# Graph network, four layers on one core: 23 of 49 target blocks of the edge layer gathered by POOL instead of sorted, and the second layer's bias added by DVE

### Which function is being tuned?

```python
edge_index = jnp.stack([src, dst])     # 206250 edges of 6250 nodes, sorted by dst, 64 features
x = _layernorm(x + _L0_gnn_ref(...))   # two graph convolutions: sums of x[src] by dst
x = _layernorm(x + _L1_gnn_ref(...))   # two weighted means of neighbours
x = _layernorm(x + _L2_gnn_ref(...))   # sums by src
x = _layernorm(x + _L3_gnn_ref(...))
...
def _L3_gnn_ref(x, edge_index, W1, b1, W2, b2):
    i, j = edge_index[0], edge_index[1]
    x_i, x_j = x[i], x[j]
    edge_feat = jnp.concatenate([x_i, x_j - x_i], axis=-1)
    h = jax.nn.relu(edge_feat @ W1 + b1)
    messages = jax.nn.relu(h @ W2 + b2)          # one message for every edge
    out = jax.ops.segment_sum(messages, j, num_segments=N_NODES)
    return out / jnp.maximum(deg, 1.0)[:, None]
```

### Which lines change?

Of the 49 target blocks, the odd ones from 3 to 47 (23 blocks, `GATHERED`) are no longer sorted. Their edges stay in the order of the input, in 36 tiles of which 35 can hold an edge (`REAL`); they take five EDGE groups (four of eight tiles, one of four with three real ones) in place of seven. Their source rows are fetched by POOL: after BY_SRC, SP stores the table of source rows to DRAM (`table3_d`, 6272 rows of 384 bytes), and POOL issues one indirect DMA of 128 rows for each tile, 23 x 35 = 805, into a ring of six groups (`fetched3`); PE adds a fetched tile with an identity matrix. The targets' place numbers of all tiles are stored by SP in CONV2 (`tgt_rows_d`), and the broadcast of a gathered group carries these alone (256 KB in place of 512). The indices are worked out by six DVE instructions in MEAN2 (`fetch_rows`). EDGE has 26 x 7 + 23 x 5 = 297 groups, with 26 x 50 + 23 x 36 = 2128 tiles in place of 2450.

The MEAN passes sort one block in each of the 26 groups, in place of two in most. In all EDGE groups the bias matmul is gone, and a new DVE instruction, `add_bias`, adds the bias row while it copies the sums from PSUM to `rest_e`; the high part and the rests are then taken from there, and the later steps of a group run one step of the loop later. The records of CONV2 are bf16, so that their transposes are too, and `tile_records` has one DVE instruction more.

```diff
+GATHERED = range(3, BLOCKS, 2)
+SORTED = [b for b in range(BLOCKS) if b not in GATHERED]
+REAL = TPB - 1
+EDGE_GROUPS = [(b, t, min(GT, tiles - t)) for b in range(BLOCKS)
+               for tiles in (TPB if b in GATHERED else BUCKETS,) for t in range(0, tiles, GT)]
+FETCHED_GROUPS = [m for m in range(EGROUPS) if EDGE_GROUPS[m][0] in GATHERED]
+FETCH_SETS = 6
...
         def sync_dense(sp):
...
+            for m in range(4):
+                load_rows(m)
+            sp.wait_ge(dense_out, CHUNKS * LAYERS)
+            sp.dma_start(table3_d.rearrange("(b p) f -> p b f", p=P), x3(5)).then_inc(table3_stored, 16)
+            for m in range(4, EGROUPS):
+                load_rows(m)
...
         def gpsimd_dense(pool):
...
+            pool.wait_ge(fetch_known, 1)
+            pool.wait_ge(table3_stored, 16)
+            for a, m in enumerate(FETCHED_GROUPS):
+                b, t, _ = EDGE_GROUPS[m]
+                if a >= FETCH_SETS:
+                    pool.wait_ge(edge_sums, FETCHED_GROUPS[a - FETCH_SETS] + 1)
+                for u in range(real_tiles(m)):
+                    at = GATHERED.index(b), t + u
+                    pool.indirect_dma_start(
+                        fetched3[:, a % FETCH_SETS, u, :], None, table3_d,
+                        bass.IndirectOffsetOnAxis(fetch_idx[:, at[0], at[1]:at[1] + 1], 0)
+                    ).then_inc(row_fetched[a % FETCH_SETS], 16)
...
         def vector_dense(dve):
...
-                    if 2 * n + 1 < BLOCKS:
-                        mark(2 * n + 1)
                     if k is not None:
                         part_q(p, k)
-                    if 2 * n < BLOCKS:
-                        rank_slots(2 * n)
+                    rank_slots(n)
                     if k is not None:
                         part_table(p, k)
-                    if 2 * n + 2 < BLOCKS:
-                        mark(2 * n + 2)
-                    if 2 * n + 1 < BLOCKS:
-                        rank_slots(2 * n + 1)
+                    if n + 1 < len(SORTED):
+                        mark(n + 1)
...
+            def add_bias(m):
+                nt = group_tiles(m)
+                dve.wait_ge(msg_sums, m + 1)
+                if m >= 3:
+                    dve.wait_ge(msg_ready, m - 2)
+                v.tensor_tensor(rest_e[:, m % 3, 0:nt * D].rearrange("p (t f) -> p t f", t=nt),
+                                bank(2 + m % 2)[:, 0:nt * D].rearrange("p (t f) -> p t f", t=nt),
+                                b2_rows[:, None, :].to_broadcast([P, nt, D]), ALU.add).then_inc(msg_biased, 1)
...
         def tensor_dense_path(pe):
...
-                        if j == PIECES - 1 and 2 * n < BLOCKS:
-                            place(2 * n)
+                        if j == PIECES - 1:
+                            place(n)
...
             def first_layer(m):
...
+                if b in GATHERED:
+                    a = fetch_slot(m)
+                    before_it = sum(real_tiles(FETCHED_GROUPS[i]) for i in range(a % FETCH_SETS, a + 1, FETCH_SETS))
+                    pe.wait_ge(row_fetched[a % FETCH_SETS], 16 * before_it)
...
+                            elif u < real_tiles(m):
+                                last = mm(to, fetched3[:, a % FETCH_SETS, u, of], ident_b[:, :], start=False,
+                                          stop=part == 2, skip_group_check=True)
...
             def second_layer(m):
...
-                mm(bank(2 + m % 2)[:, 0:nt * D], ones_b[0:3, :], b2_parts[0:3, 0:nt * D], start=True, stop=False,
-                   skip_group_check=True)
```

More of the change, by code:

```diff
@@ L1646, in quad_blocks, with gathered_of, group_tiles, block_over @@
             return min(QUAD, BLOCKS - g * QUAD)
-        def group_tiles(g):
-            return min(GT, BUCKETS - g * GT)
-        def part_over(m):
[L1653 to L1658, removed]
+        def gathered_of(k):
+            first, last = GATHERED[0] * TPB, (GATHERED[-1] + 1) * TPB
+            return recs[:, k, first:last + TPB].rearrange("p (b k) -> p b k", k=2 * TPB)[:, :, 0:TPB]
+        def group_tiles(m):
+            return EDGE_GROUPS[m][2]
+        def block_over(m):
+            return EDGE_GROUPS[m][0] if 0 <= m < EGROUPS and m == LAST_GROUP[EDGE_GROUPS[m][0]] else None
+        def part_over(m):
+            b = block_over(m)
+            return b // PER_BANK if b is not None and b % PER_BANK == PER_BANK - 1 else None
+        def fetch_slot(m):
+            return FETCHED_GROUPS.index(m)
+        def real_tiles(m):
+            return min(EDGE_GROUPS[m][2], REAL - EDGE_GROUPS[m][1])
         def sync_dense(sp):
@@ L1690, in sync_dense @@
                     store_turned(n - STREAMS)
+                at = n - BLOCKS - STREAMS - 6
+                if at >= 0 and at % 3 == 0:
+                    store_target_rows(at // 3)
+            for c in range((BLOCKS - STREAMS - 7) // 3 + 1, RCH):
+                store_target_rows(c)
             for j in range(2):
@@ L2192, in vector_dense @@
                 part_table(p, NBANK - 1)
[L2194 to L2211 removed]
+            dve.wait_ge(placed, len(SORTED))
             dve.wait_ge(dense_out, CHUNKS * LAYER[BY_SRC])
@@ L2505, in first_layer @@
                     pe.wait_ge(edge_hidden, m - 1)
+                if b in GATHERED:
+                    rows_of = slot.rearrange("p t f n -> p (t f n)")
+                    tgt = [rows_of[:, h * side * P:(h + 1) * side * P] for h in range(2)]
+                else:
+                    tgt = [slot[:, h * side:(h + 1) * side, 1, :] for h in range(2)]
                 for part in range(3):
                     for h in range(2):
-                        mm(z[h][:, 0:side * P], tgt3[:, b, part * D:(part + 1) * D],
-                           rows_of[:, h * side:(h + 1) * side, 1, :], start=part == 0, stop=False,
-                           skip_group_check=True)
+                        last = mm(z[h][:, 0:side * P], tgt3[:, b, part * D:(part + 1) * D], tgt[h],
+                                  start=part == 0, stop=False, skip_group_check=True)
@@ L2543, in add_messages @@
                                   msg_e[:, m % MSG_SETS, 2 * j + h, :, :].rearrange("p k f -> p (k f)"),
-                                  start=g == 0 and j == 0 and h == 0, stop=g == EG - 1 and j == side - 1 and h == 1,
+                                  start=t == 0 and j == 0 and h == 0,
+                                  stop=m == LAST_GROUP[b] and j == side - 1 and h == 1,
                                   skip_group_check=True)
                 last.then_inc(group_summed, 1)
-            for n in range(EGROUPS + 3):
+            for n in range(EGROUPS + 4):
                 if n < EGROUPS:
```

270 lines of the change are left out of this document (136 added, 134 removed).

### Where does the old version spend its time?

One profiled execution on the slowest core, in us unless ns is written; L12 is line 12 of the kernel. 1 busy time (PEld: TensorE's weight loads), 2 busy tenths in 40 slices (PEclk: granted clock), 3 DMA queues, 4 the chain that ended last, 5 costly groups with the idle time before them and its releaser, 6 DMA issues.

```text
span 4430.9 us, 114162 instructions
## 1 busy us (share of the span) xinstructions
PE 3692.9 (83%) x50334; PEld 2680.7 (60%) x50335; DVE 3162.4 (71%) x4651; ACT 1654.5 (37%) x3728; POOL 190.2 (4%) x187
## 2 busy tenths in 40 slices
PE   0766667666888888889989698988989999999999
PEld 0555555555666668784443343437977777777776
DVE  2877777774667674338999899993457777777777
ACT  0666666663556652001010000000014444444444
POOL 6111110100000000000000000000000000000000
PEclk7777877876899999999999799898989999999999
DMA  2788888886689988668888498778954444444442
GB/s 48 244 261 259 260 260 267 257 254 228 207 266 290 286 272 316 263 233 378 340 325 356 152 373 339 281 294 305 349 184 146 141 146 146 142 142 149 142 141 84
DMA packets 533795, 1055.49 MB, mean 238 GB/s; under 512 B 36624, under 2 KB 440656, under 8 KB 492848
## 3 DMA queue, kind: packets, MB, share of 16 engines
q1 hardware_dynamic: 525104, 1031.11, 66.5%
q0 software_dynamic: 8192, 16.99, 1.6%
HBM read 730.46 MB, written 317.56 MB: 237 GB/s over the span
## 4 chain that ended last, share of the span: by engine, by line
PE 52%; DVE 22%; ACT 13%; issue 10%; DMA 2%; POOL 1%; DVEq 0%; ACTq 0%; SPq 0%; POOLq 0%
PE acc L2400 8%; PE acc L2529 6%; ACT arena L1787 6%; PE acc L2508 5%; PE acc L2515 4%; PE acc L2483 4%; PE acc L2542 4%; PE acc L741 3%; PE acc L745 3%; DVE arena L2123 2%; ACT a_line L690 2%; PE acc L2441 2%; ACT w_line L690 2%; PE acc L2526 2%; PE acc L833 2%
## 5 line engine op out<-in xcount | busy, mean ns | idle before, releaser
L2441 PE MATMUL acc<-arena,tab 128*64 128x512 f32 (+1 forms) x2548 | 642.5, 599 | 3.7 <-DMA arena<-w_d 2.2
L745 PE MATMUL acc<-hot_c,hot_s 64*128 64x50 bf16 x12544 | 469.1, 201 | 156.4 <-issue 156.1
L690 ACT CAST a_line<-acc 128x392 bf16<-128x392 f32 x784 | 441.5, 565 | 370.0 <-PE acc L745 363.0
L741 PE MATMUL acc<-hot_c,hot_s 64*128 64x100 bf16 x6272 | 462.5, 227 | 127.6 <-issue 75.8
L745 PEld LDWEIGHTS acc<-hot_c,hot_s 64*128 64x128 bf16 x12544 | 425.8, 109 | 166.5 <-issue 166.0
L741 PEld LDWEIGHTS acc<-hot_c,hot_s 64*128 64x128 bf16 x6272 | 347.4, 102 | 242.0 <-issue 161.6
L690 ACT COPY w_line<-acc 128x392 f32<-128x392 f32 x784 | 450.3, 577 | 0.0
L2400 PE MATMUL acc<-tab,arena 128*128 128x192 bf16 x4802 | 440.9, 255 | 6.3 <-DVE r L1952 3.4
L2245 DVE SCALAR_TENSOR_TENSOR arena<-acc,arena 128x512 f32<-128x512 f32 (+1 forms) x343 | 217.5, 634 | 301.1 <-ACT arena L1887 294.7
L2400 PEld LDWEIGHTS acc<-tab,arena 128*128 128x128 bf16 x4802 | 419.2, 102 | 17.3 <-issue 5.6
L1787 ACT CAST arena<-acc 128x512 bf16<-128x512 f32 (+1 forms) x637 | 326.4, 562 | 219.1 <-PE acc L2419 216.4
(11 more groups left out here) (267 smaller groups left out, 5536.0 us busy)
## 6 DMA issues: line engine op xcount, KB each, us to landing
arena<-w_d SPq DMA_DIRECT2D x168, 1792.0 KB, 9.2
w_d<-w_line SPq DMA_DIRECT2D x49, 3136.0 KB, 17.4
arena<-a_d SPq DMA_DIRECT2D x98, 1568.0 KB, 8.1
arena<-grid_d SPq DMA_DIRECT2D x294, 512.0 KB, 3.6
a_d<-a_line SPq DMA_DIRECT2D x49, 1568.0 KB, 5.9
at_d<-arena SPq DMA_DIRECT2D x49, 1536.0 KB, 11.0
arena<-at_d SPq DMA_DIRECT2D x84, 896.0 KB, 6.6
arena<-w_d SPq DMA_DIRECT2D x14, 448.0 KB, 3.5
```

The source lines that it names most:

```text
L690: ins = nc.scalar.copy(to[:, :, :, i * WG:(i + 1) * WG], of[:, :, m, 0:BLOCKS, :])
L741: mm(to[h], hot_s[rows_of, o, j, :], hot_c[rows_of, o, j:OCT + 3 * j + 1:OCT + 2 * j, :], start=k == 0, stop=True, skip_group_check=True)
L745: last = mm(to[h][:, CW:], hot_s[rows_of, o, j, :], hot_c[rows_of, o, OCT + 3 * j + part, :], start=False, stop=True, skip_group_check=True)
L2441: last = mm(bank(6 + n % 2)[half, 0:cols], table[:, s * D:(s + 1) * D], w_pieces[:, i % W_SLOTS, d * QUAD * P:d * QUAD * P + cols], start= ...
```

### What were the times without the change?

| | us |
|---|---|
| median of 3 runs (lowest, highest) | 4412.54 (4408.51, 4425.93) |
| the profiled execution | 4432.76 |
| its span, first to last instruction | 4430.9 |
| PE busy, share of the span | 3692.9 (83%) |
| DVE busy | 3162.4 (71%) |
| ACT busy | 1654.5 (37%) |
| POOL busy | 190.2 (4%) |

### Faster or slower?

Faster: a run takes 4.1% less time than it did.

The change makes the kernel faster: **4237.5 us** (median of 4 runs, 4215.86 to 4249.56) against 4417.84 for the kernel before (4 runs), a ratio of 0.9587 with a 95% interval of 0.954 to 0.9634. The prediction was 4273, in a range of 4180 to 4400. The profiled execution took 4249.56 us; its span, 4246.7, is 184.2 shorter than the span before.

The account below looks back on a forecast made before the run. It took DVE's sorting, which delays PE, to bound MEAN, and PE to bound EDGE, with POOL pacing EDGE after the change. Terms -118 (MEAN), -5 (CONV2), -16 (EDGE) sum to -139; 4412.5 - 139 = 4273 us, range 4180 to 4400.

Parts of the forecast that it names:

- EDGE on POOL: EDGE: POOL's 805 gathers at 1.35 us pace the stage, 1133 us in all, or -16.
- the wait of L503: Gathers while counts are built: mean wait 0.19 us beside DVE instructions; half, 0.10, was taken for EDGE.
- the rival of undisturbed gathers: EDGE: POOL finds its gaps, pace 1.25 us a gather, EDGE 1052, total 4193; chance 0.20.
- near 900 us: EDGE: a sign to look for, POOL's busy time, with gathers 1.0 to 1.1 us long and 0.30 between.
- comparing stops the gathers: EDGE: `mark_rows` stops a gather for its whole length, adding 153 us; 4426 or 4346, middle 4386; chance 0.14.
- passed over as at 108.44: Trace before: a waiting gather let the next two-input DVE instruction go first too, ending 0.81 us after that one.
- the slow rival: EDGE: gathers wait one more DVE instruction; if every second does, +0.30 us, EDGE 1374, total 4515; chance 0.08.
- MEAN: MEAN passes: 23 sorts fewer save 56 us of PE work and 62 of waits, -118 in all.
- the 25 that were allowed: MEAN passes: a sign to look for, no more than some 25 us of waits of `place` and `turn_grid`.
- The bound of -160: MEAN passes: the term's far end, if all waits go and PE's clock of 0.93 and 0.90 also recovers.
- CONV2: CONV2: bf16 record transposes some -9, one more DVE instruction in each round +4; sum -5, between -10 and +5.
- The bias part: EDGE: dropping the bias matmul saves PE about 100 us, PE's part falling to about 911, hidden under POOL.

Follow-up runs that it names:

- The longer sorts: The changed kernel with four unused scans of 3.9 us behind each of the 26 sorts of the MEAN passes: 4484.16 us, MEAN 1113.6.

### Why was the prediction right, and where it was off?

**EDGE on POOL: right, but for the tail.** The prediction put 12 us ahead of the first gather, 805 times 1.35 for the gathers, 34 behind them. Measured: 11.5, then 3127.4 to 4202.1, which is 1074.7 at a pace of 1.335, then 44.6. The pace was taken between 1.25 and 1.44 by halving the wait of L503. The half was an estimate that no row of before could check, and it came out near: of the 805 gathers 479 kept to 0.94 to 0.96 us, and the other 326 had a mean of 1.153, which makes a mean wait of 0.085 us where 0.10 was taken. So the rival of undisturbed gathers fell. The tail was 10 us too short; with block 48 gathered it is still 22 to 25, so it is the closing half group and norm that were taken too low. One sign did not follow from the sum: "near 900 us" of POOL's busy time, where 805 gathers at 1.35 less 0.30 make 845; it was 828.

**Which DVE instructions hold a gather up: half right.** Two gathers beside `mark_rows` (L2279), on POOL's and DVE's rows of the timeline:

```profile
3169.47 0.75 DVE L2279 TENSOR_SCALAR arena<-arena,part_iota 128x2048 bf16<-128x2048 bf16 x1
3169.64 1.38 POOL L1814 DMA_INDIRECT tab<-table_d,qT  x1 [0.30 <-issue]
...
3568.99 0.95 POOL L1814 DMA_INDIRECT tab<-table_d,qT  x1 [0.30 <-issue]
3569.04 0.75 DVE L2279 TENSOR_SCALAR arena<-arena,part_iota 128x2048 bf16<-128x2048 bf16 x1
```

The first gather starts inside the instruction, which ends at 3170.22, and ends 0.80 us after that: held up, as beside the two-input instructions of the earlier trace rows. The second starts 0.05 us ahead of it and takes its 0.95 as if alone, and `mark_rows` takes its 0.75 too. So the rival "comparing stops the gathers" has the kind of instruction right and the extent wrong: `mark_rows` delays a gather that *starts* inside it, and doesn't stop one that runs. The Trainium skill (SBUF — State Buffer, "Who interferes with whom") has the shared ports held for the whole instruction by whoever comes first, the other blocked, where the DVE instruction takes both port pairs; the first pair agrees with it, the second does not. By that rule a gather that comes first holds `mark_rows` back and is not stopped, so the rival's 153 us, which stop it wherever it is, did not follow from the rule whole. Some `mark_rows` do wait: the 37 full ones that began 0.62 to 0.71 us after a gather took 0.75 to 0.84 us. Counted by the DVE instruction that had begun before the gather and ran on for 0.125 us or more after its start, the means were 944 ns with none (300 gathers), 1044 in `rests`, 1114 in `lowest_parts`, 1110 in `mark_rows` and 1300 in `mark_targets`, but 948 in `add_bias` (86 gathers), which has one input in PSUM. In the changed kernel none was passed over as at 108.44: but for one, held-up gathers ended 0.80 to 0.83 us after the DVE instruction in which they began, so the slow rival had no ground. A small misreading on the way: the 0.60 us that the prediction gives the one-hot of 1024 columns is the step from the start of `lowest_parts` to that of the one-hot in the earlier trace rows; the one-hot's own row has 0.69.

**MEAN: mechanism right, the term mis-sized, -118 for -162.** Its two parts came out: PE's sorting work (L2431, L2424, L2438 against the earlier trace rows) fell by 43.4 + 6.3 + 6.2 = 55.9 us for 56, and the waits of `place` and `turn_grid` by 38.7 + 28.2 = 66.9 for 62; 15.3 us of them are left, under the 25 that were allowed. A new wait of the pieces for their stream (14.3 for 3.7) takes 11 back. What was left out of the sum, and put into its bound alone, is that PE's other matmuls in the passes also take less time. The windows of both passes, before and after, and one line of the small matmuls that work on finished node rows between the pieces (L833, L843, L871 and L872 before, L846, L856, L884 and L885 after, called the node layers here):

```profile
2016.50:3038.20 1021.70, 887.65 (x5271) 413.08 (x5271) 928.89 (x1023) 95.77 (x333) 0.00 (x0) 0.91 0.79 313
2011.90:2871.70 859.80, 789.33 (x4374) 354.26 (x4375) 581.13 (x775) 71.62 (x219) 0.00 (x0) 0.94 0.88 361
...
L833 PE MATMUL acc<-ident,pairs_d 128*128 128x128 f32 x98 | 23.4, 432 | 19.8 <-DVEq L2008 19.8
...
L846 PE MATMUL acc<-ident,pairs_d 128*128 128x128 f32 x98 | 14.3, 304 | 21.4 <-DVEq L2062 21.4
```

The busy times of lines overlap. If each moment is counted to the matmul that started last, the 161.9 us come apart wholly: PE's idle time fell by 63.6, the sorting work by 53.3, the same 2548 pieces by 29.2 (633.3 to 604.1), and the node layers' matmuls by 15.8 (118.3 to 102.5). The first two make 117, for the prediction's 118; the last two, 45, were not in the sum. By the trace's record of the granted clock, the time that its lower level (1.2 GHz) cost the pieces fell from 30.3 to 21.5 us, and the node layers from 27.5 to 9.5: 27 of the 45 are the clock. The other 20 of the pieces are not. For a part, the run of pieces is broken off by other work or idle time 128 times in place of 159, and the last matmul of a run mostly holds PE for 0.52 us, one inside a run for 0.23 on average: some 9 us. The rest stays open, and all of it is rough, because the ends of matmuls are modelled in the trace. The longer sorts show the clock's part backwards: there the lower level cost the pieces 73.3 us. The bound of -160 was just too near.

**CONV2: right**, -3.6 for -5. From its first matmul to the first piece of MEAN the pass took 321.4 us before and 317.7 after, and 316.9 to 317.7 in the other kernels that have this part of the change; the rest of the table's -4.6 lies ahead of the pass. The transposes (L2414) are busy for 5.4 us in place of 16.3, and still wait 24.8 for DVE.

**The bias part: its cost was wrong, without harm to the sum.** The prediction counted it as hidden under POOL, with PE's 911 us behind. Hidden it was; but the floor behind is 984. Where there are no gathers, only 18 of the 87 us that PE saves are kept beside DVE's fifth instruction, and where there are, the gathers take longer with it. I had called DVE "nearly as long as PE" and not followed what the message sums wait for.

### What carries over to other kernels?

Where one engine's queue of equal steps sets a stage, the stage is what stands before its first step, the steps by their pace, any stop for a full ring, and what stands behind the last: choose the order of the work for both ends at once, since an end that is shortened alone comes back as a stop. Work that is moved off an engine which waits anyway is worth nothing, and costs if it lands on one that disturbs the engine that sets the pace. When waits of PE and interruptions of its runs are taken away, count what the matmuls that stay will gain, the clock's part from rows at either level: here 45 us beside the waits and the work removed, 27 of them the clock.

### What did the runs show of the hardware?

A gather of 128 rows of 384 bytes takes POOL 0.944 us and 0.30 to the next. A DVE `tensor_scalar` of 128x2048 delays only a gather that begins inside it, as an instruction with two SBUF inputs does: the gather ends 0.80 to 0.83 us behind that instruction. An input in PSUM is no sure way out: gathers that began in `add_bias` were left alone (948 ns), but 47 of 129 that began in a `rests` that reads PSUM were held, always with a full `mark_rows` next. The `tensor_reduce` of a block's sums left them alone (944 ns, 11 gathers).
